# One order for 1,000 steps: a new list of steps for a four-layer program, with its first load-dependent step moved back

### What does this kernel compute?

```python
x = x + _L0_xattn_ref(_layernorm(x), ctx, itok, ...)   # windowed attention, 3 keys a token   ("w")
x = x + _L0_ffn_ref(_layernorm(x), ...)                # causal attention ("f") and 4 experts ("m")
x = x + _L1_xattn_ref(_layernorm(x), ctx, ctx, ...)    # 16 heads of 8                        ("a")
x = x + _L1_ffn_ref(_layernorm(x), ...)                # soft tree of 256 leaves              ("t")
x = x + _L2_xattn_ref(_layernorm(x), ctx, ctx, ...)    # 16 heads of 8                        ("c")
x = x + _L2_ffn_ref(_layernorm(x), ...)                # causal attention ("l"), 8 experts    ("e")
x = x + _L3_xattn_ref(_layernorm(x), ctx, ctx, ...)    # softmax over heads                   ("o")
x = x + _L3_ffn_ref(_layernorm(x), rhs)                # int8 matmul with rhs                 ("q")
```

### What was edited?

Only the order changes, with the places and sizes of the dummies and the banks. The set of other steps is the same in both texts. `pw.o`, second in the text before, now stands behind `g2.t`, late in the window stage. The program now opens with 19 dummies, and `xt.w` and `cx.w` come directly behind them. The dummies are 224 in all, from 242. Steps of the layers "a" and "c" that read `loads_after` (`kv.a`, `bq.a`, `kv.c` and others) stand later against layer "f". `pw.l.0`, behind `gn.l`, stands a few steps of layer "a" later. In the window, a pooled product would now be written over its input; no list has such a step, so that edit changes nothing.

```diff
-STEPS = """pn.w pw.o@0 dm.18.0@1 cx.w@1 xt.w@2 cc.w xc.w cp.w dm.4.1@3 pk.w@3 kf.w nw.w@4 oh.w tb.w.0@1 sw.w tb.w.1@2 te.w.0 rw.w fl.w.0@1 te.w.1 ms.m zq.f.0
-    fl.w.1@2 fe.w.0 rt.w zm.m.0 fe.w.1 qc.w dm.5.2@3 ga.w.0@3 cn.a cn.t cn.m ga.w.1@1 ge.w.0 wf.w@2 ge.w.1 rg.w.0 ga.w.2@1 we.w ga.w.3@2 ge.w.2 gp.m
...
-    c1.f.1.0 r.f.0.010 mx.f.0.1 tf.f.1.0@4 tf.f.1.1@5 cf.f.1.0 t1.f.1.1@1 r.f.0.011 tm.f.0.1@2 c1.f.1.1 R.f.1.000@3 mx.f.0.0 R.f.1.001@6 r.f.1.000
...
-    R.a.1.110@6 R.a.1.100@2 V.a.0.01 r.a.1.110 r.a.1.100 mx.a.1.0 pw.l.0@6 v.a.0.0 m.a.0.1 w.a.0.0 R.a.1.101@2 pw.l.1@1 m.a.0.0 cw.l.0 r.a.1.101
...
+STEPS = """pn.w dm.19.0@0 xt.w@0 cx.w@1 xc.w cc.w cp.w dm.4.1@2 pk.w@2 kf.w tb.w.0@1 tb.w.1@0 te.w.0 oh.w nw.w@2 te.w.1 sw.w rt.w dm.5.2@0 fl.w.1@0 zm.m.0 rw.w
+    fl.w.0@1 fe.w.1 ms.m zq.f.0 ga.w.1@4 fe.w.0 qc.w ga.w.0@5 ge.w.1 cn.a cn.t ga.w.2@4 cn.m ge.w.0 rg.w.0 ga.w.3@5 ge.w.2 gt.w.0@4 ge.w.3 wf.w@0 kt.w.0
...
+    G.w.20@6 ps.w.22 G.w.31@2 pm.w.20 pm.w.32 G.w.21@6 ps.w.20 g2.t@4 av.w.0 pw.o@5 gc.t pm.w.30 ot.w.0@4 pm.w.21 av.w.1 oe.w.0 ps.w.21 dm.1.3@0 ot.w.1@0
...
+    v.a.0.0 R.a.1.010@2 mx.a.1.1 pw.l.0@6 r.a.1.010 w.a.0.0 r.a.1.011 R.a.1.000@2 m.a.0.0 cw.l.0 pw.l.1@4 tn.a.0 r.a.1.000 o.a.0@0 tm.a.1.1@1 R.a.1.001@6
...
-    gs, prod = [sb(f"gs{i}", [128, H, R]) for i in range(len(pooled))], [sb(f"prod{i}", [128, H, R]) for i in range(3 + len(pooled))]
-    buffer = lambda n: prod[3 + pooled.index(n)] if n in pooled else prod[own.index(n) % 3]
+    gs, prod = [sb(f"gs{i}", [128, H, R]) for i in range(len(pooled))], [sb(f"prod{i}", [128, H, R]) for i in range(3)]
+    buffer = lambda n: gs[pooled.index(n)] if n in pooled else prod[own.index(n) % 3]
```

More of the change, by code:

```diff
@@ L148, in route_top @@
     link(dve, nc.vector.tensor_tensor(hot, eq, top.unsqueeze(2).to_broadcast(wide), ALU.is_equal), step)
-STEPS = """pn.w pw.o@0 dm.18.0@1 cx.w@1 xt.w@2 cc.w xc.w cp.w dm.4.1@3 pk.w@3 kf.w nw.w@4 oh.w tb.w.0@1 sw.w tb.w.1@2 te.w.0 rw.w fl.w.0@1 te.w.1 ms.m zq.f.0
-    fl.w.1@2 fe.w.0 rt.w zm.m.0 fe.w.1 qc.w dm.5.2@3 ga.w.0@3 cn.a cn.t cn.m ga.w.1@1 ge.w.0 wf.w@2 ge.w.1 rg.w.0 ga.w.2@1 we.w ga.w.3@2 ge.w.2 gp.m
[L153 to L160, removed]
-    c1.f.1.0 r.f.0.010 mx.f.0.1 tf.f.1.0@4 tf.f.1.1@5 cf.f.1.0 t1.f.1.1@1 r.f.0.011 tm.f.0.1@2 c1.f.1.1 R.f.1.000@3 mx.f.0.0 R.f.1.001@6 r.f.1.000
[L162 to L180, removed]
-    R.a.1.110@6 R.a.1.100@2 V.a.0.01 r.a.1.110 r.a.1.100 mx.a.1.0 pw.l.0@6 v.a.0.0 m.a.0.1 w.a.0.0 R.a.1.101@2 pw.l.1@1 m.a.0.0 cw.l.0 r.a.1.101
[L182 to L195, removed]
-    sc.l.0.1@0 cq.l.0.10 mo.l.0.0 n.l.1@5 sc.l.0.5@1 mo.l.0.1 sq.l.1 sc.l.0.3@2 ex.l.0.0 mo.l.0.5 qn.l.1@6 ex.l.0.1 mo.l.0.3 rs.l.1 tp.l.0.0@0 tp.l.0.1@3
-    ce.l.0.0 sc.l.0.7@4 ex.l.0.3 sc.l.0.2@0 ce.l.0.1 mo.l.0.7 dg.l.1 tp.l.0.3@2 qe.l.1 sc.l.0.4@3 mo.l.0.2 ex.l.0.5 kk.l.1@6 tw.l.1 ce.l.0.3 tp.l.0.5@1
-    ex.l.0.2 rb.l.1@2 ex.l.0.7 tp.l.0.2@0 mo.l.0.4 la.l.1 va.l.0.0@7 ce.l.0.2 kc.l.1 tp.l.0.7@4 ex.l.0.4 va.l.0.1 sc.l.0.6@0 ce.l.0.5 ce.l.0.7 tp.l.0.4@3
-    mo.l.0.6 kp.l.1 ce.l.0.4 l1.l.1 ex.l.0.6 dm.2.12@1 va.l.0.2 l2.l.1 l3.l.1 tp.l.0.6@6 l4.l.1 ce.l.0.6 l5.l.1 dm.3.13@0 tq.l.1.00@0 kh.l.1 tq.l.1.10@1
-    va.l.0.3 tq.l.1.01@6 v.l.0 tq.l.1.11@2 cq.l.1.00 w.l.0 m.l.0 cq.l.1.01 tn.l.0 cq.l.1.11 dm.5.14@3 sc.l.1.0@4 o.l.0@0 cq.l.1.10 mo.l.1.0 sc.l.1.1@2
-    sc.l.1.2@6 mo.l.1.1 ex.l.1.0 mo.l.1.2 ex.l.1.1 dm.4.15@1 tp.l.1.0@4 ce.l.1.0 x.l.0 sc.l.1.3@2 xy.e.0 tp.l.1.1@0 ex.l.1.2 mo.l.1.3 sc.l.1.4@4 ce.l.1.1
-    sc.l.1.5@6 mo.l.1.4 ex.l.1.3 va.l.1.0@0 mo.l.1.5 n.e.0@1 tp.l.1.3@2 sq.e.0 rs.e.0 ex.l.1.5 ce.l.1.3 r1.e.0 tp.l.1.5@6 dg.e.0 tp.l.1.2@2 ce.l.1.5
-    ce.l.1.2 sc.l.1.7@6 rb.e.0@1 e2.e.0 ex.l.1.4 mo.l.1.7 sc.l.1.6@2 va.l.1.1 z.e.0 ex.l.1.7 mo.l.1.6 tp.l.1.4@4 G.e.0.0@1 ce.l.1.4 r2.e.0 tp.l.1.7@6
-    T.e.0.0 va.l.1.2 ex.l.1.6 A.e.0.0 tr.e.0@4 G.e.0.2@5 ch.e.0 ce.l.1.7 G.e.0.1@2 mk.e.0@1 tp.l.1.6@3 T.e.0.1 cme.e.0 A.e.0.1 mu.e.0.0 ce.l.1.6 mu.e.0.1
-    T.e.0.2 dm.4.16@6 va.l.1.3 A.e.0.2 v.l.1 O.e.0@1 w.l.1 m.l.1 x.e.0 n.o.0@0 tn.l.1 o.l.1@1 sq.o.0 rs.o.0 x.l.1 xq.o.0 xy.e.1 dm.7.17@2 n.e.1@2 h1.o.0
-    sq.e.1 sp.o.0 rp1.o.0 rs.e.1 rp2.o.0 s5.o.0 dg.e.1 r1.e.1 dm.9.18@0 t1.o.0@1 rb.e.1@0 c1.o.0 dm.3.19@3 sc.o.0.r@4 sc.o.0.a@6 z.e.1 e2.e.1 sc.o.0.b@2
-    to.o.0.a G.e.1.0@0 G.e.1.2@1 T.e.1.0 A.e.1.0 ex.o.0.a G.e.1.1@6 r2.e.1 T.e.1.1 sm.o.0.a A.e.1.1 dm.7.20@7 tr.e.1@7 ch.e.1 to.o.0.b mk.e.1@0 T.e.1.2
-    cme.e.1 mu.e.1.0 mu.e.1.1 A.e.1.2 ex.o.0.b to.o.0.r dm.12.21@6 O.e.1@6 x.e.1 ex.o.0.r nr.o.0.a dm.4.22@0 n.o.1@0 sq.o.1 rs.o.1 sm.o.0.b dm.4.23@1
-    va.o.0.a@1 xq.o.1 h1.o.1 rp1.o.1 sp.o.1 rp2.o.1 s5.o.1 nr.o.0.b dm.10.24@2 t1.o.1@2 c1.o.1 dm.4.25@0 sc.o.1.a@4 sm.o.0.r sc.o.1.b@2 to.o.1.a va.o.0.b
-    sc.o.1.r@6 to.o.1.r ex.o.1.a sm.o.1.a to.o.1.b ex.o.1.r nr.o.1.a ex.o.1.b nr.o.0.r sm.o.1.b dm.35.26@0 va.o.1.a@0 dm.4.27@2 va.o.0.r nr.o.1.b on.o.0
-    o.o.0@2 x.o.0 sm.o.1.r va.o.1.b n.q.0@1 sq.q.0 rs.q.0 nr.o.1.r qa.q.0 dm.16.28@2 va.o.1.r tq.q.0@2 on.o.1 cq.q.0 o.o.1@3 pr.q.0@0 x.o.1 yr.q.0 n.q.1@2
-    sq.q.1 rs.q.1 qa.q.1 dm.17.29@3 tq.q.1@3 cq.q.1 pr.q.1@0 yr.q.1""".split()
```

58 lines of the change are left out of this document (added).

### What did one profiled run look like?

The page is one execution under the profiler, slowest core; times in us unless marked ns, Lnnn a source line. Parts: engine busy times, 40 slices in busy tenths (PEclk is TensorE's granted clock), DMA queues, the critical chain, the costliest instruction groups (busy, mean ns, idle before and its releaser), DMA issues.

```text
span 410.9 us, 8515 instructions; the slowest of 8 cores (401.8 to 410.9 us)
## 1 busy us (share of the span) xinstructions
PE 345.9 (84%) x3294; PEld 219.6 (53%) x3294; DVE 263.8 (64%) x683; ACT 168.6 (41%) x342; POOL 90.9 (22%) x186
## 2 busy tenths in 40 slices
...
GB/s 174 202 98 0 2 1 2 0 2 287 239 2 2 2 3 0 2 0 0 92 128 108 2 0 2 0 2 2 2 2 1 2 2 2 2 0 4 2 3 13
DMA packets 13999, 14.23 MB, mean 35 GB/s; under 512 B 6619, under 2 KB 11336, under 8 KB 13640
## 3 DMA queue, kind: packets, MB, share of 16 engines
...
...
## 4 chain that ended last, share of the span: by engine, by line
PE 50%; DVE 14%; issue 6%; ACT 6%; SPq 4%; DMA 1%; POOL 1%; ACTq 0%; DVEq 0%; POOLq 0%
PE P L962 7%; PE P L137 4%; SPq L130 4%; PE P L970 4%; PE P L1668 3%; PE P L530 3%; PE P L898 2%; PE P L919 2%; DVE s L1362 2%; PE P L1677 2%; PE P L1060 2%; PE P L1062 2%; PE P L932 2%; PE P L1758 2%; DMA c<-in_L2x_wo 1%
## 5 line engine op out<-in xcount | busy, mean ns | idle before, releaser
L137 PE MATMUL P<-none 128*128 128x512 bf16 x242 | 61.6, 401 | 0.0
L137 PEld LDWEIGHTS P<-none 128*128 128x128 bf16 x242 | 24.5, 103 | 27.1 <-issue 6.4
L1362 DVE TENSOR_REDUCE s<-P 128x4 f32<-128x616 f32 x32 | 24.0, 793 | 12.2 <-PE P L1021 12.0
L962 PE MATMUL P<-s,arena 128*128 128x256 f32 x128 | 28.7, 380 | 0.0
L962 PEld LDWEIGHTS P<-s,arena 128*128 128x128 f32 x128 | 24.2, 190 | 3.4 <-DVE s L1305 0.2
L1270 DVE TENSOR_REDUCE s<-P 128x2 f32<-128x768 f32 (+3 forms) x22 | 23.8, 1117 | 2.4 <-PE P L882 2.3
L1127 ACT ACTIVATE s<-P 128x1024 f32<-128x1024 f32 x20 | 20.1, 1026 | 9.3 <-PE P L898 6.4
L1584 PE MATMUL P<-all_o_wq,pack 128*128 128x128 f32 x2 | 0.8, 486 | 26.8 <-DMA all_o_rhs<-in_L3f_rhs 26.8
L1982 DVE CUSTOM_DVE_ANT_0 P<-P,arena 128x256 f32<-128x256 f32 (+1 forms) x32 | 17.0, 587 | 5.5 <-PE P L1668 5.4
L1847 ACT ACTIVATE s<-P,s 128x256 f32<-128x256 f32 (+1 forms) x32 | 16.7, 585 | 3.5 <-DVE s L1982 2.9
L1668 PE MATMUL P<-early,s 128*128 128x256 bf16 (+1 forms) x96 | 17.4, 326 | 0.6 <-ACT s L1836 0.3
...
## 6 DMA issues: line engine op xcount, KB each, us to landing
...
arena<-in_L0x_outs SPq DMA_DIRECT2D x1, 640.0 KB, 13.4
all_w<-in_L2m_w SPq DMA_DIRECT2D x1, 640.0 KB, 4.9
...
```

What stands on the lines that cost most here:

```text
L137: nc.tensor.matmul(G["P"][:, bank, :].rearrange("p (n c) -> p n c", n=4), G["none"][:], G["none"][:].unsqueeze(1).to_broadcast([128, 4, 12 ...
L962: m = mm(P[:, bank, HALF * half:HALF * half + HALF], w1[:, e, half * 512 + h * 128:half * 512 + h * 128 + 128], hm[b][:, e], start=e == 0, ...
L1362: ops.tensor_reduce(nm[b][:, t, 8 * h + 4 * pg:8 * h + 4 * pg + 4].rearrange("p (i e) -> p e i", e=2), P[:, bank:bank + 2, 0:2 * LK].rearr ...
```

### How long did it take before?

| | before |
|---|---|
| median of 3 runs | 411.88 us (409.41 to 412.29) |
| profiled execution, time / span of its slowest core | 412.69 / 410.9 us |
| TensorE busy | 345.9 us, 84% (x3294) |
| VectorE busy | 263.8 us, 64% |
| ScalarE busy | 168.6 us, 41% |
| GpSimd busy | 90.9 us, 22% |
| dummy matmuls (L137) | x242, 61.6 us busy |
| chain that ended last | PE 50%, DVE 14%, issue 6%, ACT 6%, SPq 4% |

### What happened to the run time?

Change in run time: -6.2%.

| | before | after |
|---|---|---|
| median | 412.09 us (409.41 to 415.68, 4 runs) | 385.83 us (383.35 to 387.92, 4 runs) |
| ratio | | 0.9381, 95% interval 0.9295 to 0.9466 |
| span of the profiled execution | 410.9 us | 383.3 us |
| TensorE busy | 345.9 us, 84% | 344.6 us, 90% |
| VectorE busy | 263.8 us, 64% | 259.3 us, 68% |

The account below looks back on a forecast made before the run. The prediction took TensorE's queue, held by the weight fold waiting for rhs until 26.8 us, to delay the whole path. 411.9 less 25 is 386.9, taken as 386 us, between 378 and 394 us 8 times in 10.

Parts of the forecast that it names:

- The main cause: Start of TensorE's queue: without the last layer's weight fold waiting for rhs, transposes start near 8 us, not 33.4, 25 us earlier.
- Reordering has little idle time to win: TensorE from the first transposes on: 84% busy, so a new order has little idle time to win.
- It just fits: Window's largest load, 640 KB: lands at 18.4 us, its user moves from 44.9 to 19.5 us, so it is in time.
- The opening dummies: Head of TensorE's queue: 19 dummies needing only a memset run from about 1 us, take 6.6 us, end near 7.6.
- The wait that should shrink: TensorE's wait of 4.1 us for a weight scaling by GpSimd: may shrink since its user stands later.
- new waits: One or two waits from an order made from durations, of the 4.1 us wait's size, set against its possible shrinking.
- all later loads issued when the window ends: Load groups behind the window: issued when that stage ends, so they move forward with it, nearly whole.

### Why was the prediction right, and where it was off?

**The main cause, shown.** The prediction said that TensorE's queue was held until 26.8 us by its first step, the weight fold of the last layer, because rhs is the last load of the first group; that the change sets the transposes free 25 us earlier; and that these reach the end. They started 26.1 us earlier (7.35 us, from 33.40) and the median fell by 26.3 us, to 385.83. Waiting for that load again, with the new order untouched, brought 410.9 us (the kernel before took 413.9 beside it). Loading it right behind x, with the old order untouched, brought 393.3: the transposes then started 20.0 us earlier and 20.5 us reached the end. In both, the time followed the wait nearly microsecond for microsecond. The exception is the old order with the fold moved and nothing else: its transposes started 26.8 us earlier and 21.6 us reached the end.

**"Reordering has little idle time to win": small in the sum, not in its parts.** The prediction took TensorE to be 84% busy from the first transposes on. That is its share of the whole span; without the first 26.8 us it is 90% (345.9 of 384.1 us). With TensorE waiting for rhs as before, the new order is worth 0.5% (0.1 to 1.0%), some 2 us. That is a balance: over the eight cores, layer f (from the end of the window) took 62.7 to 65.5 us in the new kernel and 66.0 to 70.0 in the old one, the part behind layer a 160.4 to 164.6 and 164.3 to 169.1, but layer a 41.6 to 45.3 and 35.4 to 42.3. Where TensorE doesn't wait for rhs, the order is worth more: with the fold alone moved, the kernel took 392.3 us, not 385.8. The prediction had booked all of the gain on the moved fold. By the ratios to the kernel before (0.948 against 0.938, with intervals of 0.942 to 0.954 and 0.930 to 0.947, which overlap) the moved step alone brings some 21 of the 26 us, and the others bring the rest, about 4.

**"It just fits": the step that was too kind to the old order.** The prediction found that the largest load of the window, 640 KB (outs), lands at 18.4 us and its user comes at 19.5. That user, and the rotation of the window's table on VectorE, have moved in the new list. In the old order, freed of the wait, TensorE idled 2.12 us until 17.4 us on the slowest core; its granted clock then fell to half, and the window of that core took 66.4 us instead of 57.0. Three cores that idled for 0.3 to 0.9 us there kept their clock and lost nothing; a fourth, with 0.3 us, had 0.93 of it and its window took 59.8 us. With the rotation put ahead of the step before it on VectorE (rw.w, a root) that idle time vanished on all cores. Two cores still lost their clock, where the user of outs stood at 18 us and its load had not come (waits of 0.32 and 1.06 us), and a third lost some of it (0.86) without such a wait. So on most cores the new order keeps TensorE fed where the loads are now tight. That these two moves together are the whole of what the window lost was not tried; the time with one of them (390.2 us, ratio 0.925 to 0.957) doesn't settle it. They are not the whole of the 4 us: with the fold alone moved, three cores ended the window as early as in the new kernel (64.6 to 65.1 us), and took 165.2 to 166.5 us behind layer a, where the new kernel took 160.4 to 164.6. Which of the many moved steps saves time there stays open. That the context step stood behind a load (seg, the fourth of the program) was not the reason: moving that load's first user away left the time at 394.3 us.

**The opening dummies.** The prediction kept 6.6 us of dummies ahead of the transposes, and they measured 6.47. Without them the transposes started 3.3 us sooner, but the first four took 1.09 us instead of 0.60, and the window ended later (66.5 to 67.7 us on the eight cores, against 64.0 to 66.6). The Trainium skill, "TensorE: Matmul & The Clock Gate", section "What's actually happening", says that the half rate is the array's default and that activity lifts it. The lengths of these matmuls agree; the granted clock of the profile reads 1.00 in both kernels there.

**The wait that should shrink did not.** The prediction hoped that TensorE's 4.1 us wait for a weight scaling by GpSimd would shrink, since its user stands later, and set new waits against it. The user does not stand later: in both lists 170 steps of TensorE (dummies not counted) are ahead of it, and the same number of steps of layer a. On the slowest core the wait was 5.7 us, and 3.3 us of another joined it. Over the cores the first was 0.3 to 5.8 us before and 4.6 to 5.9 after, and the second, absent before, 1.2 to 3.4. TensorE was busy for 10.97 of the 20 us from 180 to 200, at a mean granted clock of 0.66. This is where layer a gave back the 4 us that layer f had won: the lead was 29.0 us at the end of the experts and 24.9 at the end of that attention. The cause is of the same kind as at the start. A small GpSimd step for a later layer (gr.e) stood in front and waited 18.0 us for the last late load; a mask step and the weight scaling behind it were ready. It stood in front of the scaling in the old list too, and waited 11.2 to 16.6 us there. Moving that one step behind them brought 379.1 us, from 385.8 (ratio 0.918 against 0.938, with intervals that do not touch), and the wait to 0.37 us or less. The second wait stayed, at 1.3 to 2.9 us: it hangs on a copy of ScalarE that waits for another late load. The prediction had all later loads issued when the window ends; these are issued when the experts have ended (from 171.7 us), so the lead could not bring them nearer to users in the layer behind. TensorE's own rows name only the scaling; that the scaling itself stood behind a waiting step shows in GpSimd's rows alone.

The prediction took 25 us for the start and nothing net for the rest. Measured were some 21 us for the moved fold alone and about 4 for the other moves, with gains and losses of 3 to 6 us in single stretches that nearly cancel. That the sum agreed to 0.2 us is luck.
